# Centring before the projections, scaling after them, and a share of the head products on GpSimd, in a Perceiver layer

## What was changed

The norms of x1 and x2 no longer wait for a variance before the projection. VectorE adds and sums x in one instruction, subtracts the mean (`centre`), and x minus its mean goes to TensorE; the mean square runs beside it, and the reciprocal deviation is applied later: squared in the scale of q's copy, in the Square and in the product of the head norm, in the router's logits, and, halved, in the tanh and in the weights of the experts. ScalarE copies k and v to SBUF too (`kd`, `vd`), and GpSimd, reading those copies, makes 5 of the 16 head products and 2 of the sums, one of the two scaled softmax blocks, and 3 of the 8 (now half as large) products of weighted values. VectorE's pair sums take one operand from PSUM. k is projected before q. The splits of expert weights move: on GpSimd `gate_up_lo(4)` goes around the root, `gate_up_lo(5)` behind the head products, `down_lo(0)` and `down_lo(1)` behind the weighted values, the rest behind the first expert's hidden units; on ScalarE `gate_up_hi(7)` goes from ahead of the first tanh to behind the first expert. There are fewer dummy products.

```diff
-        x1n = x2n = h2
+        x1c = x2c = h2
...
             act.wait_ge(qkv_done, 1)
+            nc.scalar.activation(kd[:], ps[:, 5, 0:C].rearrange("p (d s) -> p d s", d=D2), ACT.Copy).then_inc(q2_kept, 1)
+            act.wait_ge(qkv_done, 2)
+            act.wait_ge(qscale_ready, 1)
             nc.scalar.activation(qd[:], ps[:, 4, 0:C].rearrange("p (d s) -> p d s", d=D2), ACT.Copy,
-                                 scale=D2 ** -0.5).then_inc(q2_kept, 1)
+                                 scale=qscale[:, 0:1]).then_inc(q2_kept, 1)
+            act.wait_ge(qkv_done, 3)
+            nc.scalar.activation(vd[:], ps[:, 1, 0:C].rearrange("p (h d) -> p h d", h=NH), ACT.Copy).then_inc(v2_kept, 1)
             gate_up_hi(POOL_HI + 1)
...
-            nc.scalar.activation(sq[:], ps[:, 0, 0:C].rearrange("p (h d) -> p h d", h=NH), ACT.Square).then_inc(sq_done, 1)
+            nc.scalar.activation(sq[:], ps[:, 0, 0:C].rearrange("p (h d) -> p h d", h=NH), ACT.Square,
+                                 scale=rstd[:, 1:2]).then_inc(sq_done, 1)
...
-                nc.scalar.activation(th[:, e % 2, :], ps[:, 4 + e % 2, :], ACT.Tanh, scale=0.5).then_inc(th_done, 1)
+                if e == 0:
+                    act.wait_ge(half_rstd_ready, 1)
+                nc.scalar.activation(th[:, e % 2, :], ps[:, 4 + e % 2, :], ACT.Tanh,
+                                     scale=half_rstd[:, 0:1]).then_inc(th_done, 1)
...
-            gate_up_hi(7)
             tanh(0)
             for e in range(E):
                 if e + 1 < E:
@@ -416,6 +429,8 @@
                 hidden_hi(e)
                 if 2 <= e + 2 < E:
                     down_hi(e + 2)
+                if e == 0:
+                    gate_up_hi(7)
 
 
...
             pool.wait_ge(w_split, 3)
+            gate_up_lo(4, (0,))
             pool.wait_ge(var_ready, 3)
-            root(1, mv[:, 1, 1:2], LN_EPS)
-            pool.wait_ge(xn_ready, 2)
-            gate_up_lo(4)
+            root(1, msq[:, 0:1], LN_EPS)
+            pool.wait_ge(x1T_rest, 1)
+            gate_up_lo(4, (1,))
+
+            def product(half, d):
+                rows = slice(half * NH, (half + 1) * NH)
+                return nc.gpsimd.tensor_tensor(prod[d][:, half * BANK:(half + 1) * BANK].rearrange("p (a b) -> p a b", a=NH),
+                                               qd[:, d, rows].unsqueeze(2).broadcast_to([P, NH, SUB]),
+                                               kd[:, d, :].unsqueeze(1).broadcast_to([P, NH, SUB]), ALU.mult)
+
+            pool.wait_ge(q2_kept, 2)
+            for half in range(2):
+                cols = slice(half * BANK, (half + 1) * BANK)
+                link(product(half, 6))
+                link(product(half, 7))
+                nc.gpsimd.tensor_tensor(prod[6][:, cols], prod[6][:, cols], prod[7][:, cols], ALU.add).then_inc(pool_part, 1)
+            product(1, 5).then_inc(pool_part, 1)
             gate_up_lo(5)
+
+            pool.wait_ge(srec_ready, 1)
+            nc.gpsimd.tensor_tensor(dif[:], shifted[:, 0:NH, 0:NH],
+                                    srec[:, 0:NH].unsqueeze(2).broadcast_to([P, NH, NH]), ALU.mult).then_inc(pool_dif, 1)
+            pool.wait_ge(dif_ready, 1)
+            pool.wait_ge(v2_kept, 1)
+
+            def weighted(h, dst):
+                heads = slice(h, h + 2)
+                return nc.gpsimd.tensor_tensor(dst.rearrange("p (h a d) -> p h a d", h=2, a=NH),
+                                               dif[:, :, heads].rearrange("p a h -> p h a").unsqueeze(3).broadcast_to([P, 2, NH, HD]),
+                                               vd[:, heads, :].unsqueeze(2).broadcast_to([P, 2, NH, HD]), ALU.mult)
+
+            weighted(10, prod[2][:, 0:BANK]).then_inc(pool_pv, 1)
+            weighted(12, prod[2][:, BANK:2 * BANK]).then_inc(pool_pv, 1)
+            link(weighted(14, prod[3][:, 0:BANK]))
+            nc.gpsimd.tensor_tensor(prod[3][:, 0:C], prod[3][:, 0:C], prod[3][:, C:2 * C], ALU.add).then_inc(pool_pv, 1)
             down_lo(0)
             down_lo(1)
             pool.wait_ge(var_ready, 5)
-            root(2, mv[:, 2, 1:2], LN_EPS)
-            pool.wait_ge(xn_ready, 3)
-            for e in (6, 7):
-                gate_up_lo(e)
-                down_lo(e - 4)
+            root(2, msq[:, 1:2], LN_EPS)
+            pool.wait_ge(h_done, 1)
+            down_lo(2)
+            gate_up_lo(6)
+            down_lo(3)
+            gate_up_lo(7)
...
-            keep_clock(12)
+            keep_clock(6)
 
             pe.wait_ge(xn_ready, 2)
-            turn(3, x1n).then_inc(xT_ready, 1)
-            keep_clock(5)
+            turn(3, x1c).then_inc(xT_ready, 1)
+            keep_clock(4)
             pe.wait_ge(w_split, 2)
             pe.wait_ge(xT_kept, 2)
             pe.wait_ge(x1T_rest, 1)
-            for n, bank in enumerate((4, 5, 1)):
+            for n, bank in ((1, 5), (0, 4), (2, 1)):
                 project_split(ps[:, bank, 0:C], x1T_hi, x1T_lo, wqkv_hi, wqkv_lo,
                               slice(n * C, (n + 1) * C)).then_inc(qkv_done, 1)
-            keep_clock(3)
-            score_parts = (0, 1, 2, 3, 4, 5, 6)
-            for half in range(2):
-                for n, buf in enumerate(score_parts):
-                    pe.wait_ge(dve_part, len(score_parts) * half + n + 1)
-                    last = nc.tensor.matmul(ps[:, 6 + half, :], ident, prod[buf][:, half * BANK:(half + 1) * BANK],
-                                            start=(n == 0), stop=(n == len(score_parts) - 1))
-                last.then_inc(s_done, 1)
-            keep_clock(29)
-
-            for n in range(3):
-                pe.wait_ge(pv_part, n + 1)
-                for h in range(4):
-                    last = nc.tensor.matmul(ps[:, 0, 0:C], ident, prod[n][:, h * C:(h + 1) * C],
-                                            start=(n == 0 and h == 0), stop=(n == 2 and h == 3))
-            last.then_inc(pv_done, 1)
-            keep_clock(10, 3)
+            keep_clock(1)
+
+            def add_score(half, sem, count, buf, first=False, last=False):
+                pe.wait_ge(sem, count)
+                return nc.tensor.matmul(ps[:, 6 + half, :], ident, prod[buf][:, half * BANK:(half + 1) * BANK],
+                                        start=first, stop=last)
+
+            add_score(0, dve_part, 1, 0, first=True)
+            add_score(0, dve_part, 2, 1)
+            add_score(0, dve_part, 3, 2)
+            add_score(0, pool_part, 1, 6)
+            add_score(0, dve_part, 4, 4)
+            add_score(0, dve_part, 5, 5, last=True).then_inc(s_done, 1)
+            add_score(1, dve_part, 6, 1, first=True)
+            add_score(1, pool_part, 2, 6)
+            add_score(1, pool_part, 3, 5)
+            add_score(1, dve_part, 7, 3)
+            add_score(1, dve_part, 8, 4, last=True).then_inc(s_done, 1)
+            keep_clock(18)
+
+            def add_heads(sem, count, src, first=False, last=False):
+                pe.wait_ge(sem, count)
+                blocks = range(src.shape[-1] // C)
+                for h in blocks:
+                    ins = nc.tensor.matmul(ps[:, 0, 0:C], ident, src[:, h * C:(h + 1) * C],
+                                           start=first and h == 0, stop=last and h == blocks[-1])
+                return ins
+
+            add_heads(pv_part, 1, prod[0][:, 0:BANK], first=True)
+            add_heads(pv_part, 2, prod[0][:, BANK:2 * BANK])
+            add_heads(pool_pv, 1, prod[2][:, 0:BANK])
+            add_heads(pv_part, 3, prod[1][:, 0:BANK])
+            add_heads(pool_pv, 2, prod[2][:, BANK:2 * BANK])
+            add_heads(pv_part, 4, prod[1][:, BANK:BANK + C], last=True).then_inc(pv_done, 1)
+            keep_clock(8, 3)
             pe.wait_ge(o_ready, 3)
             turn(1, o1f).then_inc(oT_ready, 1)
-            keep_clock(5, 3)
+            keep_clock(4, 3)
             pe.wait_ge(w_split, 3)
             pe.wait_ge(oT_kept, 3)
             pe.wait_ge(oT_rest, 3)
             project_split(ps[:, 2, 0:C], oT_hi, oT_lo, wo2_hi, wo2_lo, slice(0, C)).then_inc(wo_done, 1)
-            keep_clock(11)
+            keep_clock(5)
 
             pe.wait_ge(xn_ready, 3)
-            turn(3, x2n).then_inc(xT_ready, 1)
-            keep_clock(5)
+            turn(3, x2c).then_inc(xT_ready, 1)
+            keep_clock(4)
...
+            def add_and_sum(out, a, b, n):
+                link(nc.vector.tensor_tensor_reduce(out=out, in0=a, in1=b, scale=1.0, scalar=0.0, op0=ALU.add, op1=ALU.add,
+                                                    accum_out=xsum[:, n:n + 1]))
+
+            def centre(out, src, n):
+                return nc.vector.scalar_tensor_tensor(out, xsum[:, n:n + 1].broadcast_to([P, C]), -1.0 / C, src,
+                                                      ALU.mult, ALU.add)
+
+            def mean_square(src, n):
+                nc.vector.tensor_tensor_reduce(out=junk[:], in0=src, in1=src, scale=1.0 / C, scalar=0.0, op0=ALU.mult,
```

(147 more changed lines are left out.)

9 lines of the change are left out of this document (1 added, 8 removed).

## The program it belongs to

```python
def _layernorm(x, axis=-1, eps=1e-05):
    m = jnp.mean(x, axis=axis, keepdims=True)
    v = jnp.var(x, axis=axis, keepdims=True)
    return (x - m) / jnp.sqrt(v + eps)

# _L0_attn_ref: b, n = 1, 128; H = 16 heads, D = 8
q = _split_qk(x @ Wq.T, b, n) * SCALE           # (b, n, 32, 8)
k = _split_qk(x @ Wk.T, b, n)
v = (x @ Wv.T).reshape(b, n, H, 2 * D).transpose(0, 2, 1, 3)
att = jax.nn.softmax(jnp.einsum('bnqd,bnkd->bnqk', q, k), axis=-1)   # 32 x 32 for each token
diff = att[:, :, :H, :H] - lam * att[:, :, H:, H:]
out = jnp.einsum('bnah,bhnd->bnad', diff, v)
out = out * jax.lax.rsqrt(jnp.mean(out * out, axis=-1, keepdims=True) + EPS)
out = out * (1.0 - LAM_INIT)
return out.reshape(b, n, DIM) @ Wo.T + bo

# _L0_ffn_ref: router logits, top 2 of 8 experts, then for each expert
hidden = jax.nn.silu(gate) * up                 # gate, up = split(x @ gu.T)
acc = acc + w[:, None] * (hidden @ dp.T)

x = x + _L0_xattn_ref(_layernorm(x, axis=-1), ctx_2048, mask_BxS2_bk0, ...)
x = x + _L0_attn_ref(_layernorm(x, axis=-1), ...)
x = x + _L0_ffn_ref(_layernorm(x, axis=-1), ...)
```

## The kernel as it stood

| what | before |
|---|---|
| median of 3 runs (lowest to highest) | 184.56 us (184.26 to 184.96) |
| the profiled execution: its own time, and its span | 185.29 us, 183.5 us |
| busy: TensorE, VectorE, GpSimd, ScalarE | 175.3, 118.5, 104.1, 86.6 us |
| granted TensorE clock, mean | 0.991 |
| cross-attention projected: first op of x1 | 99.66 us |
| x1 normalised: its turn on TensorE | 102.72 us |
| first product of heads | 105.88 us |
| first product of weighted values | 124.63 us |
| sums of weighted values end | 132.54 us |
| first op of x2 | 137.01 us |
| x2 normalised: its turn on TensorE | 139.54 us |
| router logits on TensorE | 141.10 us |
| first expert's hidden units turned | 148.55 us |
| last matmul ends | 180.87 us |

### One profiled run, no edit

One profiled execution on the slowest core, in us unless ns is written; L12 is line 12 of the kernel. 1 busy time (PEld: TensorE's weight loads), 2 busy tenths in 40 slices (PEclk: granted clock), 3 DMA queues, 4 the chain that ended last, 5 costly groups with the idle time before them and its releaser, 6 DMA issues.

```text
span 183.5 us, 3517 instructions
## 1 busy us (share of the span) xinstructions
PE 175.3 (96%) x1434; PEld 141.3 (77%) x1434; DVE 118.5 (65%) x187; ACT 86.6 (47%) x156; POOL 104.1 (57%) x66
## 2 busy tenths in 40 slices
PE   7699999999999999999999999999899989999993
PEld 7486899867777777777779863499699868888893
DVE  2498497886867777868514399999443874444442
ACT  3275454455666576657672180050054544444430
POOL 0239998069204899999950799500007419985510
PEclk9879999999999999999999999999999999999999
DMA  5960098999999984005019100000083197000000
GB/s 162 343 255 0 4 189 187 201 213 209 236 208 280 422 302 179 0 21 211 4 29 368 66 2 0 0 0 4 0 314 143 19 392 244 37 0 4 0 0 29
DMA packets 6436, 24.18 MB, mean 132 GB/s; under 512 B 1298, under 2 KB 1810, under 8 KB 4628
## 3 DMA queue, kind: packets, MB, share of 16 engines
q1 hardware_dynamic: 5876, 22.91, 41.1%
q10 hardware_dynamic: 544, 1.05, 1.8%
HBM read 17.53 MB, written 0.13 MB: 96 GB/s over the span
## 4 chain that ended last, share of the span: by engine, by line
PE 77%; DVE 13%; DMA 3%; ACT 3%; issue 1%; POOL 1%; POOLq 0%; DVEq 0%
PE ps L523 24%; PE ps L596 11%; PE ps L633 10%; PE ps L619 9%; PE ps L788 6%; PE ps L577 4%; PE ps L725 4%; DMA ctx_raw<-in_ctxT 3%; DVE prod L950 3%; DVE prod L998 3%; PE ps L772 2%; PE ps L605 2%; PE ps L669 1%; PE ps L733 1%; ACT gate_up_hi L356 1%
## 5 line engine op out<-in xcount | busy, mean ns | idle before, releaser
L884 DVE TENSOR_REDUCE part_max<-ps 128x1 f32<-128x1024 f32 x32 | 39.1, 1223 | 13.9 <-PE ps L596 13.9
L347 ACT ACTIVATE probs<-ps 128x512 f32<-128x512 f32 x64 | 34.7, 595 | 17.9 <-PE ps L619 17.7
L484 POOL TENSOR_TENSOR gate_up_lo<-gate_up,gate_up_hi 128x1024 fp32r<-128x1024 f32 x16 | 37.7, 2382 | 1.4 <-DVE h L1024 0.5
L489 POOL TENSOR_TENSOR down_lo<-down,down_hi 128x1024 fp32r<-128x1024 f32 x8 | 19.5, 2445 | 11.8 <-ACT down_hi L362 11.8
L577 PE MATMUL ps<-cs 128*128 128x128 f32 x180 | 22.0, 276 | 0.0
L577 PEld LDWEIGHTS ps<-cs 128*128 128x128 f32 x180 | 21.2, 192 | 0.7 <-issue 0.7
L633 PE MATMUL ps<-probs,vals 128*32 128x128 f32 x512 | 20.7, 279 | 0.1
L435 POOL TENSOR_SCALAR rstd<-mv 128x1 f32<-128x1 f32 x3 | 0.8, 280 | 34.4 <-DVE mv L836 34.4
L1046 DVE SCALAR_TENSOR_TENSOR th<-th,ps 128x512 f32<-128x512 f32 x8 | 5.5, 687 | 15.7 <-ACT th L403 15.7
L633 PEld LDWEIGHTS ps<-probs,vals 128*32 128x32 f32 x512 | 12.0, 109 | 4.6 <-ACT probs L347 0.3
L725 PE MATMUL ps<-prod,cs 128*128 128x512 f32 x28 | 12.4, 596 | 0.3 <-DVE prod L963 0.3
(11 more groups left out here) (177 smaller groups left out, 353.9 us busy)
## 6 DMA issues: line engine op xcount, KB each, us to landing
gate_up<-in_wgu SPq DMA_DIRECT2D x8, 1024.0 KB, 6.4
down<-in_wdn SPq DMA_DIRECT2D x8, 512.0 KB, 4.6
kstack_a<-k_hi SPq DMA_DIRECT2D x8, 256.0 KB, 4.4
kstack_b<-k_hi SPq DMA_DIRECT2D x8, 256.0 KB, 5.1
ctx_raw<-in_ctxT ACTq DMA_DIRECT2D x2, 512.0 KB, 6.7
ctx_raw<-in_ctxT SPq DMA_DIRECT2D x2, 512.0 KB, 8.0
kstack_a<-k_lo SPq DMA_DIRECT2D x4, 256.0 KB, 4.8
kstack_b<-k_lo SPq DMA_DIRECT2D x4, 256.0 KB, 5.3
```

The costliest lines, as they stand in the source:

```text
L347: nc.scalar.activation(probs[:, g % PT, :], ps[:, 4 + g % 2, :], ACT.Exp).then_inc(expd, 1)
L484: nc.gpsimd.tensor_tensor(gu_lo[e][:, kc, :], gu_w[e][:, kc, :], gu_hi[e][:, kc, :].bitcast(F32), ALU.subtract).then_inc(gu_lo_done, 1)
L489: nc.gpsimd.tensor_tensor(dn_lo[e][:], dn_w[e][:], dn_hi[e][:].bitcast(F32), ALU.subtract).then_inc(dn_lo_done, 1)
L884: nc.vector.tensor_reduce(part_max[:, a:a + 1], ps[:, 2 * (a % 2):2 * (a % 2) + 2, :], AX.XY, ALU.max).then_inc(piece_max, 1)
```

## A guess before measuring

The change was to act on the serial middle, x1's first operation to the first hidden turn, with TensorE binding what follows: 1.5 + 3.5 + 2 + 0.4 + 0.4 + 0.9 = 8.7, less about 0.5, so 176.4 us, range 173.8 to 179.4.

## Timing with the edit

New time over old: 0.9575, so faster.

| what | before | after |
|---|---|---|
| median (lowest to highest), 4 runs each in turn | 184.76 us (184.26 to 185.26) | 177.06 us (176.65 to 177.61) |
| ratio of the times, 95% interval | | 0.9575 (0.955 to 0.96) |
| span of the profiled execution | 183.5 us | 175.3 us |
| granted TensorE clock, mean | 0.991 | 1.000 |

The kernel is 7.7 us faster. The table gives the places where one stage hands over to the next, from the chain of waits and, where the chain of the kernel after takes another way (the turns, the first product of heads, the first op of x2), from the engines' timelines. The differences add up to 8.25 us; x1's first operation came 0.08 us later, and the span shrank by 8.2 us. The granted clock was 1.00 in all of these stages.

What follows compares the result with a forecast made beforehand.

Steps and rivals of the forecast that it cites:

- The norms: Norms of x1 and x2: variance and root leave the path, 1.6 us less each; q's later copy gives back some 0.5 us.
- The head products: Head products to first weighted value: GpSimd's seven operations (8.5 us) run beside VectorE's fourteen (about 9), about 3.5 us less.
- the fear that broadcast operands would double GpSimd's time: GpSimd's products and weighted values: broadcast operands cost twice the plain rate, about 12 us more, near 188 us; chance slower 0.04.
- The weighted values: Weighted values to the end of their sums: VectorE's and GpSimd's shares take some 5 us each, one matmul remains, 2 us less.
- The load and the split ahead of x2's copy: Second norm: most of its gain goes into waiting for the seventh expert's load and split; 0.3 to 0.5 us stay.
- The router: Ahead of the first tanh: the last gate_up split (1.90 us) leaves the chain, TensorE hides half, 0.9 us less.
- The dummy products: Shorter dummy runs: about 0.4 us less around the first norm and 0.4 us less after the head norm.
- VectorE held behind GpSimd: VectorE operations caught behind GpSimd's: about 0.5 us taken off the gain, an estimate.

## Looking back

### Why the prediction was right, and where it was not

**The main cause.** The serial middle of the kernel got shorter, most of it (5.4 of the 8.2 us of span) from the first head product to the end of the sums of weighted values. In the head products two engines bound the time before: VectorE worked without a pause for 13.81 us (1.2 us of it a sum held beside GpSimd's work), and TensorE's 14 identity sums, at 0.89 us each, ended 0.15 us after it. The change shortened both: TensorE adds 11 parts instead of 14, and VectorE's work falls to 10.38 us, as GpSimd takes seven operations. Neither is enough alone, as undoing them showed (the kernel before stood at 185.28 us beside these runs, at 184.76 us beside the changed kernel): with VectorE's three pair sums given back to TensorE the kernel took 179.2 us (the median of three runs; a fourth, of 182.15 us, lost time ahead of x1) instead of 177.06, although VectorE had less to do and waited 4.37 us at the end; with GpSimd's whole share given back to VectorE, and TensorE's sums kept at 11, it took 182.78 us. In the weighted values VectorE set the pace before (5.86 us, and TensorE's last four blocks behind it); now TensorE's 11 blocks run through in 5.09 us. The norms made 2.3 us more, counted from x1's first operation on: with both as before the kernel took 179.14 us.

**The norms: right.** It was forecast that taking variance and root off the path saves 1.6 us each, and that q's copy, now behind the second projection, gives 0.5 us back. Measured: 1.65, 1.59 and 0.47 us.

**The head products: size right, limit incomplete.** 3.5 us was forecast for this stage and the softmax behind it, 3.31 us came. The step said that the time before was nearly all VectorE's, and put GpSimd's seven operations beside VectorE's fourteen as what sets the stage. Its engine times were good: VectorE's products and sums ended 8.84 us after the first began (about 9 forecast), GpSimd's operations took 8.02 us (8.5 forecast), and the fear that broadcast operands would double GpSimd's time did not come true. What it left out is TensorE's count of sums, which stood level with VectorE before and ends the stage now. With the same help from GpSimd, less work on VectorE and 14 sums on TensorE, the stage took 13.43 us against 13.97 before, only 0.54 us less. That the forecast came near is luck as far as this limit goes: three sums fewer on TensorE (2.7 us) are worth nearly as much as what leaves VectorE (3.4 us). The chain of waits of the kernel before had the hint: in the second half its longest step was TensorE's eight sums, 7.15 us.

**The weighted values: right.** 2 us was forecast, 2.08 us came. With all eight products back on VectorE in the new, smaller pieces the stage took 7.73 us against 7.91 us before: the pieces alone are worth 0.2 us, or about 0.4 us if the lower granted clock of that stretch is allowed for, and GpSimd's help the rest.

**The load and the split ahead of x2's copy: mechanism right.** It was forecast that the seventh expert's weights land 4.9 us after the sums of weighted values, that their split then holds up x2's copy, and that 0.3 to 0.5 us of the second norm's gain stay. The load took 4.85 us and 0.62 us were lost, so 0.97 us stayed: x2's turn came 5.5 us after the sums, not the 5 us assumed, since the shorter dummy products that were to bring it forward gave nothing. These two misses cancel: the load starts when the sums end (126.07 us, the sums at 126.05), and the copy stands behind load and split, so a turn that comes later only waits less. From the end of the sums to the logits 0.8 us was forecast in all, and 0.84 us came. With the split put behind the copy the kernel ran 0.75 us shorter from x1 on.

**The router: size nearly right, cause incomplete.** 0.9 us was forecast for taking the last split (1.90 us) off the way to the first tanh; 0.71 us came. But that move was not needed. In the run that put the seventh expert's split behind the copy, a split of 2.00 us stood ahead of the first tanh again, and from the logits to the first hidden units turned it took 6.72 us, as short as in the changed kernel (6.74). Something else had left the same way: the router's subtraction on VectorE, beside GpSimd's split before, took 0.23 us instead of 1.88, and with it gone there was room for a split. Whether taking the split off would have been enough by itself no run shows.

**The dummy products: wrong.** 0.8 us was forecast for shorter runs of them, half around the first norm, half in the head norm. Nothing came. From the last copy of accumulators in the cross-attention to x1's first operation it took 3.75 us against 3.78 before, from x1's turn to the first projection 1.46 us both times, and the head norm took 0.13 us longer. The chain of waits before ran through the head norm's dummy products, 2.23 us of them, but VectorE's result was ready only 0.10 us ahead of the turn, so shorter runs of them could give no more than that. The late scale made that result later: the Square took 0.47 us instead of 0.38, the product 0.48 instead of 0.43.

**VectorE held behind GpSimd: wrong.** 0.5 us was taken off the gain for that. In the middle part none was seen; on the contrary, two such holds of the kernel before went away (the last section has the numbers). This 0.5 us, with small gains elsewhere, made up for the 0.3 us missing at the first norm, where shorter dummy products were to help, and for 0.2 us each at the head products and the router. So the total, 8.2 us less, met the span's 8.2 in part by luck; the medians moved by 7.7.

### What to carry to other kernels

Where one engine makes parts and another adds them, count the adder's work too: a stage busy with products can be bound by the sums behind them as well, and then moving products away is worth little unless the adder's count falls too. A third, slower engine earns its place by making room for that, even at nearly twice the time per operation. When a stage gets shorter, look at what was started by its end (here a weight load, and a split that stands ahead of x2's copy on ScalarE): it stands nearer to the critical path than before. And where fillers such as dummy products stand on the chain of waits, look at when the input of the next step was ready: the difference is all that shorter fillers can give.

### What the runs showed of the hardware

Some of VectorE's operations whose operands all lay in SBUF were held while GpSimd worked. In the kernel before, VectorE's timeline has the same sum of two products twice, once beside GpSimd's split and once without it, and the router's subtraction, which ended at 144.31 us, just behind GpSimd's split (144.27 us):

```profile
110.79 1.86 DVE L963 TENSOR_TENSOR prod<-prod,prod 128x512 f32<-128x512 f32 x1
...
117.47 0.69 DVE L963 TENSOR_TENSOR prod<-prod,prod 128x512 f32<-128x512 f32 x1
...
142.43 1.88 DVE L1030 TENSOR_SCALAR lex<-lg,lmax 128x8 f32<-128x8 f32 x1
```

In the kernel after, with one input of the sum in PSUM and GpSimd idle at the router:

```profile
107.89 0.69 DVE L1043 TENSOR_TENSOR prod<-ps,prod 128x512 f32<-128x512 f32 x1
...
135.37 0.23 DVE L1127 TENSOR_SCALAR lex<-lg,lmax 128x8 f32<-128x8 f32 x1
```

The sum takes 0.69 us beside GpSimd's work. The Trainium skill, "SBUF — State Buffer", section "SBUF: two separate sides", says that VectorE and GpSimd share one pair of ports as a lock held for a whole instruction, which a VectorE operation with two SBUF inputs, or in a two-port mode, takes; the traces agree, with 1.86 against 0.69 us for the sum. That the operand in PSUM freed the sum is read from these rows; no run put it back into SBUF. For the kernel's time the held sum cost little: TensorE waited only 0.33 us for it, since it still had parts to add. The held subtraction stood on the chain of waits to the first tanh, behind which TensorE stood still for 0.88 us before; in the kernel after there is no such wait.

GpSimd's timeline of the kernel after, products with broadcast operands beside a plain sum of the same size:

```profile
104.91 2.18 POOL L523 TENSOR_TENSOR prod<-qd,kd 128x512 f32<-128x512 f32 x2
107.17 1.28 POOL L532 TENSOR_TENSOR prod<-prod,prod 128x512 f32<-128x512 f32 x1
```

A product with both operands broadcast took 1.09 us, less than the plain sum's 1.28 us. ScalarE's activations took longer with a scale read from a tile than with a constant: the tanh of 128x512 0.69 us instead of 0.60.
